# The order of sixteen 32x32 matmuls in a convolution step: row group first or column group first

## What was changed

The two loops over the sixteen matmuls of a step are exchanged. Before, all four column groups of a row group come one after another; after, all four row groups of a column group do. The operands, the number of instructions, the banks and the signal at the end are the same.

```diff
             def conv_step(n, qs, m):
-                for r in range(NR):
-                    for j in range(NB):
+                for j in range(NB):
+                    for r in range(NR):
                         mm = pe.matmul(Y[r][C * j:C * (j + 1), HL * qs[0]:HL * (qs[-1] + 1)],
                                        conv_st[C * r:C * (r + 1), m].rearrange("k o p -> k (o p)"),
                                        xs[C * r:C * (r + 1), n % NX, qs[0]:qs[-1] + 1, j, SH * m:SH * m + L - 1:SH],
                                        start=(m == 0), stop=(m == MS - 1), tile_position=(C * r, C * j))
```

## The program it belongs to

```python
conv = lax.conv_general_dilated(x, weight, window_strides=(1,), padding=[(4, 4)],
                                feature_group_count=4)
conv = conv + einsum('nd,od->no', c, c_weight)[:, :, None] + bias[None, :, None]
a_scale = max(abs(conv), axis=-1) / 127
x_q = round(conv / a_scale)                      # w_q and w_scale likewise
x = x + float16((x_q @ w_q.T) * a_scale * w_scale.T)
...
mixed = einsum('boi,bih->boh', agg_w, x) + agg_b[:, :, None]
x = x + scale * einsum('bsi,if->bsf', mixed, kernel * 2.0 - 1.0)
```

## The kernel as it stood

| | value |
|---|---|
| median of 2 runs | 134.77 us (134.22 to 135.33) |
| the profiled execution's own time | 135.54 us |
| its span in the profile | 133.8 us |
| TensorE, matmuls | 119.8 us busy (90%), 1,811 instructions |
| TensorE, weight loads | 85.4 us busy (64%), 1,811 |
| VectorE | 72.3 us (54%) |
| ScalarE | 45.7 us (34%) |
| GpSimd | 64.9 us (49%) |
| mean granted TensorE clock | 0.974 of full |

### One profiled run, no edit

How to read it: one execution, slowest core, us unless ns; L and a number is a source line. 1 busy time by engine, 2 the same in 40 slices (tenths; PEclk the granted TensorE clock), 3 DMA queues, 4 the chain that set the end, 5 groups by cost and what they waited for, 6 DMA issues and landing times.

```text
span 133.8 us, 4401 instructions
## 1 busy us (share of the span) xinstructions
PE 119.8 (90%) x1811; PEld 85.4 (64%) x1811; DVE 72.3 (54%) x176; ACT 45.7 (34%) x91; POOL 64.9 (49%) x89
## 2 busy tenths in 40 slices
PE   5999859997569979998999999999999998799970
PEld 5885328865227656766666775777677776587840
DVE  2425606712444068707874991887499198646422
ACT  0404108297430165137316304331630631331200
POOL 7931230820083308830784576088357728856420
PEclk9999999999955999999999999999999999999999
DMA  1999999999207600281947858494240431222222
GB/s 19 220 228 333 212 284 216 214 220 224 38 0 176 147 3 0 81 204 45 238 150 189 241 127 252 115 225 127 77 162 0 162 101 56 78 83 78 78 78 78
DMA packets 11778, 18.60 MB, mean 139 GB/s; under 512 B 2184, under 2 KB 3048, under 8 KB 11760
## 3 DMA queue, kind: packets, MB, share of 16 engines
q1 hardware_dynamic: 10736, 18.10, 52.3%
q10 hardware_dynamic: 864, 0.20, 1.0%
q0 software_dynamic: 160, 0.04, 0.3%
HBM read 14.12 MB, written 4.19 MB: 137 GB/s over the span
## 4 chain that ended last, share of the span: by engine, by line
PE 78%; DVE 10%; issue 6%; ACT 2%; DMA 2%; DVEq 0%; ACTq 0%
PE ps L309 25%; PE ps L354 11%; PE ps L357 10%; PE ps L346 9%; PE ps L339 9%; PE ps L288 3%; PE ps L331 2%; DVE res L565 2%; PE ps L369 2%; DMA conv_pad<-in_L_cond_weight_dram 2%; DVE delta L550 2%; PE ps L267 1%; PE ps L243 1%; DVE c_scale L534 1%; DVE conv_spread L453 1%
## 5 line engine op out<-in xcount | busy, mean ns | idle before, releaser
L309 PE MATMUL ps<-xs,conv_st 32*32 32x256 f32 x1280 | 34.5, 446 | 2.1 <-issue 2.0
L765 POOL TENSOR_TENSOR x<-xr,delta 128x512 f32<-128x512 f32 x16 | 18.7, 1167 | 32.1 <-DVE delta L550 32.1
L309 PEld LDWEIGHTS ps<-xs,conv_st 32*32 32x32 f32 x1280 | 20.4, 111 | 12.1 <-issue 6.7
L757 POOL TENSOR_SCALAR rounded<-ysb,c_inv 128x256 f32<-128x256 f32 x32 | 14.7, 478 | 18.0 <-DVE c_inv L536 18.0
L520 DVE TENSOR_REDUCE row_max<-ysb 128x2 f32<-128x512 f32 x16 | 10.9, 682 | 23.1 <-ACT ysb L659 23.0
L671 ACT ACTIVATE z_hi<-z 128x512 fp32r<-128x512 f32 x16 | 10.1, 632 | 36.8 <-DVE z L558 36.8
L771 POOL TENSOR_TENSOR z_lo<-z,z_hi 128x512 fp32r<-128x512 f32 x16 | 20.4, 1276 | 4.5 <-ACT z_hi L671 3.4
L354 PE MATMUL ps<-sign,z_hi 128*128 128x512 f32 x64 | 18.7, 414 | 1.8 <-DVE res L565 1.7
L339 PE MATMUL ps<-wq,xq 128*128 128x512 f16 x64 | 17.4, 396 | 2.3 <-ACT xq L665 1.9
L346 PEld LDWEIGHTS ps<-mix,x 128*128 128x128 f32 x128 | 17.6, 200 | 2.5 <-issue 0.4
L346 PE MATMUL ps<-mix,x 128*128 128x128 f32 x128 | 17.7, 284 | 0.0
(11 more groups left out here) (98 smaller groups left out, 90.6 us busy)
## 6 DMA issues: line engine op xcount, KB each, us to landing
xs<-in_x_dram SPq DMA_DIRECT2D x32, 256.0 KB, 5.7
xr<-in_x_dram SPq DMA_DIRECT2D x16, 256.0 KB, 4.7
out_dram<-res SPq DMA_DIRECT2D x16, 256.0 KB, 2.0
q_raw<-in_L_ffn_weight_dram SPq DMA_DIRECT2D x4, 256.0 KB, 6.5
sign_raw<-in_L_ffn_kernel_dram SPq DMA_DIRECT2D x1, 256.0 KB, 10.9
w_sb<-in_L_cond_W_dram ACTq DMA_DIRECT2D x2, 64.0 KB, 5.1
cond_raw<-in_cond_dram ACTq DMA_DIRECT2D x1, 32.0 KB, 2.0
b_col<-in_L_cond_b_dram ACTq DMA_DIRECT2D x2, 0.5 KB, 5.8
```

What stands on the lines that cost most here:

```text
L309: mm = pe.matmul(Y[r][C * j:C * (j + 1), HL * qs[0]:HL * (qs[-1] + 1)], conv_st[C * r:C * (r + 1), m].rearrange("k o p -> k (o p)"), xs[C ...
L757: last = nc.gpsimd.tensor_scalar(rounded[:, t % 4, g, :], ysb[:, t % 4, g, :], c_inv[:, q, h, g:g + 1], ROUND, ALU.mult, ALU.add)
L765: nc.gpsimd.tensor_tensor(x1[:, t % NX1, :], xr[:, t % 4, :], delta[:, t % 2, :], ALU.add)\
```

## On the chip

Run time went down by 2.1%.

| | before | after |
|---|---|---|
| median, all executions timed together | 135.32 us, 26 (134.22 to 137.30) | 135.31 us, 27 (131.28 to 136.63) |
| profiled execution's own time | 135.54 us | 133.63 us |
| its span | 133.8 us | 131.9 us |
| mean granted clock, by the records | 0.974 | 0.905 |

The medians agree to 0.01 us. The ratio that the comparison gives is 0.9791, 95% interval 0.9733 to 0.985, and it rests on the three shortest executions of the new order (131.28, 132.59 and 132.86 us), because executions more than 1.5% above a kernel's own fastest are left out and 131.28 us set that bound.

The account below looks back on a forecast made before the run. TensorE was taken as the bound in the convolution. Half of a possible 1.1 us, 0.5 us in each of eight convolutions, made 4 us; 134.8 minus 4 gave 130.8 us, range 125.5 to 138.

Parts of the forecast that it names:

- TensorE bounds the kernel in the convolution: Convolution, 33.5 us of the 133.8 us span: TensorE sets the pace, so nearly all of the 4 us shortens the kernel.
- the lull inside a step of sixteen matmuls: Each convolution step: some 0.3 us with few matmuls starting, read as row-group crowding; removing part saves 0.5 us per convolution.
- both orders might share the cause of the lull: Convolution steps: a cause common to both orders leaves the time at 134.8 us; within 2% had chance 0.31.
- a load might wait for a running matmul of its own row group: Convolution's 40 steps: exposed weight loads add 0.2 us a step, kernel about 143 us; slower by over 2% had chance 0.24.

## Looking back

### Why the prediction was half right: the range held, the gain did not come

**Main cause.** The new order does not change how long the array takes. At the full clock a convolution of 160 instructions takes 3.51 to 3.54 us in the profiles of either order, but for the sixth, which holds a lull of its own in both (4.28 us before, 4.00 after). Of the 1.9 us by which the profiled execution was shorter, 1.6 us lie in the first 52 us, chiefly where its clock was high sooner, and 0.3 us in the sixth convolution, which in another execution of the old order took 4.00 us too. The second convolution took 4.42 us with a median matmul of 407 ns, against 5.14 us with 623 ns. The measured ratio of 0.979 rests on three short executions of 27, while the medians are 135.31 and 135.32 us. Timed again, the new order took 1.004 of the old one's time (1.000 to 1.008) and the unchanged old order against itself 0.9925 (0.988 to 0.997). At a like clock record the medians of the new and the old order are 135.80 and 136.08 us where the mean is over 0.96, and 134.61 and 134.64 us where it is lower.

**That TensorE bounds the kernel in the convolution, so that nearly all of a gain there shortens the kernel,** was right only in part. In the trace before, the turn starts at 70.47 us, ahead of the end of the fifth convolution at 70.53. But when the middle steps streamed half the columns, a steady convolution fell from 3.51 to 2.84 us, and of the 3.16 us by which the last five were shorter together only 1.6 us came through, as TensorE then stood still 0.76 and 0.68 us behind two of them. One execution shows this; what TensorE waited for is open.

**That the lull inside a step of sixteen matmuls (the number in flight falls by almost half, then the loads come in a crowd) comes from eight neighbours crowding one row group** was the step that failed. It gave the forecast its 0.5 us for each of eight convolutions, 4 us in all, 130.8 us. With the row group changing at every matmul the lull stayed: 27 in flight, then 16, where the old order had 28 and 15, and in the fourth convolution of either order no matmul starts for 0.16 to 0.19 us once a step. In the sharpest contrast, four tiles in turn all in one row group or all in one column group, a full-clock convolution took 6.78 to 6.85 against 6.72 to 6.74 us, and four loads were in flight beside eight matmuls of their own row group just as beside eight spread over all four. The Trainium skill, TensorE: Matmul & The Clock Gate, section "The mechanism", says that a weight load overlaps with running matmuls only where the row group differs, though the same section also lets a load go ahead of running matmuls into a background weight buffer. The first sentence alone would have set the two kernels apart; the trace has them at most 2% apart, with loads running beside matmuls of their row group, and the measurement decides. Whether such a buffer is at work here, no run shows.

**That both orders might share the cause of the lull, such as the two halves of one matmul on the same tile, and nothing would move** was named with a chance of 0.31 and is what happened. Halving the columns of three steps took 0.22 us from each, twice the 112 ns by which one matmul got shorter. This fits a step that lasts as long as a tile needs for its two halves plus a remainder, some 0.25 us (0.48 less two times 0.112) if the other half of the columns costs the same 112 ns again; each tile is used once a step in either order. With four tiles in turn a tile's instructions start some 0.23 us apart, which agrees. That it is the two halves that hold a step up is argued from these numbers, and what makes up the remainder was not tried.

**That a load might wait for a running matmul of its own row group, about 143 us,** did not happen: no steady convolution got longer, and with four tiles of one row group the loads ran beside its matmuls.

**What the estimate lacked** was the clock. The page before showed it near 1.00 up to 36 us (each digit a slice of 3.3 us, in tenths, 9 for 0.9 or more), and I took it at its word:

```profile
PEclk9999999999955999999999999999999999999999
```

The lengths of the matmuls at 11 and 26 us, 623 ns, would have shown the low level. With them the spread of 2 to 4 us between executions is no surprise. The range of 125.5 to 138 us held because it was wide enough to take in the unchanged time of 134.8 us; that isn't a sign that its main step was right.

**What stays open**: executions under 133 us were seen three times in 39 timed ones of the new order and never in 61 of the old. If the order made no difference, all three would fall to the new one by chance about once in eighteen times. The clock is the main difference found in the traces, but none of those three left one, so whether the order makes an early rise likelier isn't settled.

### What to carry to other kernels

Here, where all sixteen 32x32 tiles are used once a round, the two orders among them took the same time. What moved a convolution was how soon a tile is used again (3.5 us after sixteen matmuls, 6.7 us after four) and how many columns it streams (2.84 us with half of them in three steps of five), so look at these first. Before counting a shorter stage in full, ask what TensorE will wait for behind it: here half of such a gain was lost. To compare two kernels whose clock rises at different moments, compare stretches at the same clock, and time the old kernel against itself before believing 1 or 2%. Check a granted clock of 1.00 at the start of a trace against the length of a matmul whose length at the full clock is known.

### What the runs showed of the hardware that was not expected

- Until its first record the trace reports the clock as 1.00, though matmuls last 623 ns in place of about 390. An execution with a lower mean is therefore often the shorter one: 134.6 us in the median up to 0.96, 135.8 to 136.1 us above. It is no rule: the two lowest means of the old order, 0.857 and 0.858, belong to its two longest executions of the repetition, 137.38 and 137.32 us.
- Two orders of the same work, equal within 2% at the full clock, were 23.46 us apart in total: the slower one had a convolution of 12.27 us with every matmul near 623 ns, and others of 9.67 and 9.52 us were partly so.
- A load ran beside matmuls of its own row group: 0.28 us into a convolution with four tiles of one row group, eight matmuls and four loads were in flight, as many as with four row groups.
- An early rise doesn't always pay. In the profiled execution of the new order timed again, TensorE stood 3.88 us in the middle of the second convolution with no releaser that the trace shows:

```profile
21.07 1.72 PE L309 MATMUL ps<-xs,conv_st 32*32 32x256 f32 x50
26.67 4.36 PE L309 MATMUL ps<-xs,conv_st 32*32 32x256 f32 x110 [3.88 <-issue]
```

  The same kind of stop, 1.99 us before and 2.59 us after, splits the first convolution in the two profiles. Its cause was not tried.
